# Recurrence steps spaced by other QUOTA numbers in a two-layer macaron kernel

## The chip, the cores and the metric

The kernel runs on one core of a Trainium2 chip. The metric is the device time of one execution in microseconds (us). TensorE is called PE in the profile, VectorE DVE, ScalarE ACT, GpSimd POOL and SyncE SP. PE's clock is granted at one of two levels, 2.4 GHz (shown as 1.00) or 1.2 GHz (0.50).

## What the reference computes

The input is x of shape (4, 1024, 128). Six blocks are added to it one after the other, each on a layer norm of x:

```
x = x + 0.5 * L0_ffn(layernorm(x))    # causal attention over 4 entries + 8 experts, top 2
x = x + L0_attn(layernorm(x))         # hierarchical attention, 16 heads
x = x + 0.5 * L0_ffn(layernorm(x))
x = x + 0.5 * L1_ffn(layernorm(x))    # binarised 128 -> 512 -> 128, gelu
x = x + L1_attn(layernorm(x))         # a recurrence with 32 states, then an MLP 128 -> 512 -> 128
x = x + 0.5 * L1_ffn(layernorm(x))
```

The recurrence in L1_attn runs over all 1024 positions, for the 4 entries at once:

```
def step(state, inp):
    xb_t, xd_t = inp
    state = jnp.tanh(state @ A.T + xb_t)
    out = state @ C.T + xd_t
    return (state, out)
```

## The kernel before

The sequence of 1024 positions is cut into 8 groups of 128 positions. There are three phases: the first expert block (`causal_moe_ffn`), the hierarchical attention, and `ffn_and_recurrence` (line 822), which computes the last four blocks together. Only the last one is touched. It begins to run recurrence steps at 960 us of the span.

In `ffn_and_recurrence` each engine has a program of its own, written out by Python loops, and they meet by semaphores. The loop over g from -1 to 8 (line 1257 for PE) is a pipeline; I call one turn of it a pass. Pass g works on group G = g + 1 in the expert block (`experts`, line 1164) and in the first binarised MLP (k = "a"), on group h = g - 1 behind the recurrence (the mix `p_mix`, the MLP "r" and the second binarised MLP "z"), and it runs the recurrence of group g between all this. The end of a pass is `p_input(G)` (line 1144), which writes the input part of the next group's recurrence, and then the next pass starts with its head: with `dense` set, the up products of expert 0 (`e_up`, line 1084), four transposes (`p_turn1`, line 1018), the mix (lines 1155 and 1158, the first with only 32 rows of the array) and the up products of expert 1, and no step between them. Behind the head come the down products of expert 0 (line 1109). A second dense stretch stands in the middle of the pass, at the start of `second` (line 1201). The router's four products (line 1068) come ahead of it in passes up to 5 (pass 6 has none, since no group is left for the experts); they write 8 columns each.

A recurrence step (line 992) is one f32 product of 32 states for 4 entries, which the trace shows as two MATMUL records, and a tanh on ScalarE (line 1287), for which the next step waits. Every other product is shown as two records too, so a row "x2" is one product; a transpose (line 1018) is one record. PE keeps count of the work that it has put out, in ns that the author wrote beside each kind, and places a step by this rule (lines 996 to 1009):

```
def spend(ns):
    if dense[0]:
        return
    ...
    credit[0] += ns
    if credit[0] >= quota[0] and scanned[0] < limit[0]:
        step()
        credit[0] = min(credit[0] - quota[0], quota[0])
```

A down product counts 245, half an up product 470, a transpose 150, a router product 200. `quota[0]` is `QUOTA[g]` (line 1261). What is left of the pass's 128 steps is issued in a row at its end, by `pause(128)` (line 1272). PE records after how many steps each result is issued and needed, and ScalarE's program (`between`, line 1291) places its tanhs around its gelus and copies by these counts. VectorE's, GpSimd's and SyncE's orders don't depend on them.

Of the kernel before, what the change touches and what calls it, by code (L numbers as in the profile page):

```python
# [821 lines left out]
def ffn_and_recurrence(nc, S, out, s_store, tag):  # L822
# [8 lines left out]
    with ExitStack() as ctx:  # L831
# [98 lines left out]
        with nc.Block() as block:  # L930
# [46 lines left out]
            def _(pe):  # L977
# [279 lines left out]
                for g in range(-1, GROUPS + 1):  # L1257
                    G, h = g + 1, g - 1
                    limit[0] = 128 * min(max(g + 1, 0), GROUPS)
                    credit[0] = 0.0  # L1260
                    quota[0] = QUOTA[g]
                    if G < GROUPS:
# [365 lines left out]


DBG = False  # L1630
QUOTA = {-1: 0.0, 0: 400.0, 1: 400.0, 2: 400.0, 3: 400.0, 4: 400.0, 5: 380.0, 6: 350.0, 7: 100.0, 8: 0.0}

# [948 lines left out]
```

## Time and profile before

| | us |
|---|---|
| median of 3 runs | 1860.77 (1860.73 to 1862.9) |
| the profiled execution | 1860.73 |
| its span, first to last instruction | 1858.9 |
| PE busy | 1632.0 (88%) |
| DVE busy | 983.1 (53%) |
| ACT busy | 825.6 (44%) |
| POOL busy | 193.4 (10%) |

The span is what the trace covers; the execution's time is 1.8 us longer. The mean granted PE clock over the span is 0.885. The page's digits show a row of 40 slices of 46.5 us each; the last phase begins at the 21st.

### The profile page before, as it was taken

How to read it: one execution, taken by the hardware profiler on the slowest of the kernel's cores; microseconds unless marked ns; L12 is line 12 of the kernel's file. 1: busy time of each engine (PE TensorE's matmuls, PEld its weight loads, DVE VectorE, ACT ScalarE, POOL GpSimd, SP SyncE). 2: the span in 40 equal slices, each digit the busy share in tenths (PEclk: the TensorE clock that was granted, in tenths of full speed). 3: DMA queues.
4: the chain of work that ended last, by engine and by line, in shares of the span. 5: the costliest groups of instructions: out<-in, count | busy, mean ns of one | idle time of the engine just before them, and what ended most of it. 6: DMA issues, size and time to landing. Idle time of an engine off the chain costs nothing.

```text
span 1858.9 us, 35078 instructions
## 1 busy us (share of the span) xinstructions
PE 1632.0 (88%) x13496; PEld 1199.2 (65%) x13496; DVE 983.1 (53%) x2976; ACT 825.6 (44%) x2353; POOL 193.4 (10%) x313
## 2 busy tenths in 40 slices
PE   4898899586988869968879899999999999999876
PEld 3666677356757558567756567676676767767555
DVE  5678675487688787877543243433434332322202
ACT  2444554465656646643433334443444444434321
POOL 2221120100001001002111010011010100000000
PEclk8999999797988979979888598989989898999656
DMA  7000000000000000000000000000000000000000
GB/s 187 1 1 1 1 1 1 1 2 2 2 2 2 2 2 2 1 2 2 1 1 1 1 1 1 6 1 7 1 1 7 1 7 1 7 1 1 6 7 6
DMA packets 12071, 13.02 MB, mean 7 GB/s; under 512 B 1712, under 2 KB 10704, under 8 KB 11344
## 3 DMA queue, kind: packets, MB, share of 16 engines
q1 hardware_dynamic: 11904, 10.77, 2.2%
q8 instruction: 107, 1.75, 0.4%
q14 instruction: 60, 0.49, 0.1%
HBM read 8.67 MB, written 2.10 MB: 6 GB/s over the span
## 4 chain that ended last, share of the span: by engine, by line
issue 47%; POOL 3%; POOLq 2%; PE 1%; DVE 0%; DVEq 0%
POOL att_big L747 1%; POOL r_root_p L954 0%; POOL r_root_r L954 0%; POOLq L953 0%; POOL r_root_a L954 0%; POOL r_root_z L954 0%; PE r_up L1084 0%; POOLq L738 0%; POOLq L730 0%; PE r_down L1136 0%; POOL r_roots L946 0%; POOLq L736 0%; POOLq L945 0%; POOLq L732 0%; POOLq L734 0%
## 5 line engine op out<-in xcount | busy, mean ns | idle before, releaser
L1287 ACT ACTIVATE r_state<-r_scan 32x4 f32<-32x4 f32 x1024 | 170.5, 167 | 503.7 <-PE r_scan L992 492.9
L992 PEld LDWEIGHTS r_scan<-r_state,rnnA 128*32 128x32 f32 x2048 | 150.9, 115 | 242.8 <-ACT r_state L1287 136.1
L992 PE MATMUL r_scan<-r_state,rnnA 128*32 128x4 f32 x2048 | 240.1, 188 | 30.5 <-ACT r_state L1287 30.5
L1486 DVE SCALAR_TENSOR_TENSOR x_all<-r_down,r_weight,x_all 128x128 f32<-128x128 f32 x256 | 72.1, 345 | 279.8 <-PE r_down L1109 279.8
L1109 PE MATMUL r_down<-moe,r_hT 128*128 128x128 f32 x1024 | 206.0, 321 | 0.0
L1084 PE MATMUL r_up<-r_x2T,moe 128*128 128x256 f32 x512 | 171.5, 440 | 3.6 <-ACT r_hT L1359 3.2
L1109 PEld LDWEIGHTS r_down<-moe,r_hT 128*128 128x128 f32 x1024 | 151.3, 206 | 6.8
L2240 DVE TENSOR_TENSOR att_big<-at_ring,att_big 128x512 f16<-128x512 f32 x192 | 124.1, 686 | 46.0 <-ACT att_big L1892 45.3
L331 PEld LDWEIGHTS f_down<-moe,f_hT 128*128 128x128 f32 x1024 | 126.1, 195 | 31.2 <-issue 25.7
L1892 ACT ACTIVATE att_big<-at_ring 128x512 f16<-128x512 f32 x192 | 111.4, 596 | 65.5 <-PE at_ring L2043 63.3
L331 PE MATMUL f_down<-moe,f_hT 128*128 128x128 f32 x1024 | 127.5, 279 | 3.5 <-ACT f_hT L218 3.5
L322 PE MATMUL f_up<-f_x2T,moe 128*128 128x512 f32 x256 | 122.0, 603 | 5.5 <-ACT f_hT L218 5.5
L2043 PE MATMUL at_ring<-at_keys,att_M 128*128 128x512 f16 x384 | 105.6, 395 | 15.9 <-DVE at_coarse_q L2227 9.1
L533 DVE SCALAR_TENSOR_TENSOR x_all<-f_down,f_weight,x_all 128x128 f32<-128x128 f32 x256 | 71.9, 344 | 69.9 <-PE f_down L331 69.8
L218 ACT ACTIVATE f_hT<-f_up 128x512 f32<-128x512 f32 x128 | 75.3, 596 | 65.8 <-PE f_up L322 64.5
L1084 PEld LDWEIGHTS r_up<-r_x2T,moe 128*128 128x128 f32 x512 | 88.3, 203 | 12.9 <-ACT r_hT L1359 5.9
L1359 ACT ACTIVATE r_hT<-r_up 128x256 f32<-128x256 f32 x256 | 91.0, 374 | 11.1 <-PE r_up L1084 11.0
L2340 DVE SCALAR_TENSOR_TENSOR att_big<-at_ring,att_big 128x512 f16<-128x512 f32 x128 | 81.4, 683 | 21.7 <-ACT att_big L1936 21.2
L2136 PE MATMUL at_s<-att_Nhi,att_big 128*128 128x128 f16 x1024 | 91.3, 219 | 0.0
L2062 PEld LDWEIGHTS at_s<-at_keys,att_big 128*128 128x128 f16 x768 | 63.8, 97 | 37.7 <-DVE att_big L2240 22.5
L2136 PE MATMUL at_s<-att_Nlo,att_big 128*128 128x128 f16 x512 | 87.5, 219 | 0.0
L2062 PE MATMUL at_s<-at_keys,att_big 128*128 128x16 f16 x768 | 71.4, 171 | 18.2 <-DVE att_big L2240 18.2
(332 smaller groups left out, 2976.2 us busy)
## 6 DMA issues: line engine op xcount, KB each, us to landing
x_all<-in_x SPq DMA_DIRECT2D x8, 256.0 KB, 7.6
moe<-in_moe SPq DMA_DIRECT2D x2, 1024.0 KB, 10.1
out<-x_all SPq DMA_DIRECT2D x8, 256.0 KB, 2.3
att_big<-in_att_wq SPq DMA_DIRECT2D x1, 512.0 KB, 7.2
att_big<-in_att_wk SPq DMA_DIRECT2D x1, 512.0 KB, 9.1
att_big<-in_att_wv SPq DMA_DIRECT2D x1, 512.0 KB, 11.0
att_big<-in_att_wo SPq DMA_DIRECT2D x1, 512.0 KB, 10.9
bin<-in_bin SPq DMA_DIRECT2D x2, 256.0 KB, 4.5
```

The costliest lines, as they stand in the source:

```text
L322: nc.tensor.matmul(up[c % UP_RING][:, :], w1[:, c * 128:(c + 1) * 128], x2T[b][:, :], start=True, stop=True).then_inc(s_up, 1)
L331: last = nc.tensor.matmul(down[e % 2][:, s * 128:(s + 1) * 128], hT[c % H_RING][:, s * 128:(s + 1) * 128], w2[:, c * 128:(c + 1) * 128], s ...
L992: nc.tensor.matmul(at(scan[b][0:STATE, :], t), rnnA[:, :], last, start=False, stop=(t == 127), skip_group_check=True).then_inc(s_step, 1)
L1084: ins = nc.tensor.matmul(up[u % 2][:, half], weights, rhs[:, half], start=(j == 0), stop=True, skip_group_check=True)
L1109: ins = nc.tensor.matmul(down[e % 2][:, s * 128:(s + 1) * 128], hT[c % H_RING][:, s * 128:(s + 1) * 128], w2[:, c * 128:(c + 1) * 128], st ...
L1287: nc.scalar.activation(at(state[b][0:STATE, :]), at(scan[b][0:STATE, :]), ACT.Tanh).then_inc(s_tanh, 1)
L1359: nc.scalar.activation(hT[c % H_RING][:, half], up[u % 2][:, half], ACT.Gelu_apprx_tanh).then_inc(s_h, 1)
L1892: nc.scalar.activation(XH[c % 2][:, :, h, :], ring[n % RING][:, :].rearrange("p (q i) -> p q i", i=BLK), ACT.Copy).then_inc(s_xhi, 1)
L2043: last = nc.tensor.matmul(ring[n % RING][:, :], att[w][:, h * D:(h + 1) * D], src(lo), start=(i == 0), stop=(i == 2))
L2062: nc.tensor.matmul(o, lh, keys[:, blk, 0, :], start=True, stop=False)
L2136: last = nc.tensor.matmul(sbk[t % 2][:, 0:D], y[t % 2][:, h, :], att[w][:, h * D:(h + 1) * D], start=(h == 0 and n == 0), stop=(h == HEADS ...
L2240: dve.tensor_tensor(XL[c % 2][:, :, h, :], ring[n % RING][:, :].rearrange("p (q i) -> p q i", i=BLK), XH[c % 2][:, :, h, :], ALU.subtract) ...
```

## The change

Six of the ten numbers of QUOTA are raised: by 30 for passes 1 to 4, by 25 for pass 5, by 30 for pass 6 and by 60 for pass 7. With a larger number PE puts out more of its other work between two steps.

```diff
-QUOTA = {-1: 0.0, 0: 400.0, 1: 400.0, 2: 400.0, 3: 400.0, 4: 400.0, 5: 380.0, 6: 350.0, 7: 100.0, 8: 0.0}
+QUOTA = {-1: 0.0, 0: 400.0, 1: 430.0, 2: 430.0, 3: 430.0, 4: 430.0, 5: 405.0, 6: 380.0, 7: 160.0, 8: 0.0}
```

The order of PE at the end of pass 1 (r_scan is written by steps; line 1136 is a down product of the MLP "z", line 1146 the input product, line 1084 the head of pass 2):

```order
-L1136 MATMUL r_down<-bin,r_h_post 128x128
-L992 MATMUL r_scan<-r_state,rnnA 32x4
-L1136 MATMUL r_down<-bin,r_h_post 128x128 x2
-L992 MATMUL r_scan<-r_state,rnnA 32x4
 L1146 MATMUL r_scan<-r_nT_p,rnnB 32x512
-L992 MATMUL r_scan<-r_state,rnnA 32x4 x3
+L992 MATMUL r_scan<-r_state,rnnA 32x4 x10
 L1084 MATMUL r_up<-r_x2T,moe 128x256 x4
 L1018 MATMUL front<-ident,att_big 128x128 x4
```

Seven steps more stand in a row ahead of the head (in passes 1 to 4; from 4 to 8 in pass 5, and from 6 to 10 in pass 6), and as many fewer between the products of the pass.

The order of PE behind the head, at the down products of expert 0 in pass 2 (the same in passes 1 to 4):

```order
 L1109 MATMUL r_down<-moe,r_hT 128x128 x2
 L992 MATMUL r_scan<-r_state,rnnA 32x4
-L1109 MATMUL r_down<-moe,r_hT 128x128
-L992 MATMUL r_scan<-r_state,rnnA 32x4
-L1109 MATMUL r_down<-moe,r_hT 128x128 x2
-L992 MATMUL r_scan<-r_state,rnnA 32x4
-L1109 MATMUL r_down<-moe,r_hT 128x128
+L1109 MATMUL r_down<-moe,r_hT 128x128 x2
+L992 MATMUL r_scan<-r_state,rnnA 32x4
+L1109 MATMUL r_down<-moe,r_hT 128x128 x2
```

The third and fourth step move back by one down product each. The counts of PE's products are the same in both kernels, and DVE, POOL and SP have the same order.

## Rows read from the trace of the kernel before

**Rows 1.** The page: PE's busy time, and its 40 slices.
```profile
PE 1632.0 (88%) x13496; PEld 1199.2 (65%) x13496; DVE 983.1 (53%) x2976; ACT 825.6 (44%) x2353; POOL 193.4 (10%) x313
...
PE   4898899586988869968879899999999999999876
```

**Rows 2.** Window of pass 2: length, busy PE, PEld, DVE, ACT, POOL, clock, DMA.
```profile
1184.30:1297.80 113.50, 112.37 (x664) 79.22 (x664) 44.27 (x166) 47.19 (x199) 13.93 (x23) 0.92 0.01 4
```

**Rows 3.** PE timeline in pass 3: start, length, instruction, in brackets idle before.
```profile
1341.40 0.23 PE L992 MATMUL r_scan<-r_state,rnnA 128*32 128x4 f32 x2
1341.56 0.71 PE L1109 MATMUL r_down<-moe,r_hT 128*128 128x128 f32 x4
1342.20 0.23 PE L992 MATMUL r_scan<-r_state,rnnA 128*32 128x4 f32 x2
1342.35 0.49 PE L1109 MATMUL r_down<-moe,r_hT 128*128 128x128 f32 x2
1342.77 0.23 PE L992 MATMUL r_scan<-r_state,rnnA 128*32 128x4 f32 x2
```

**Rows 4.** PE timeline, a row of ten steps in pass 0.
```profile
1018.25 0.23 PE L992 MATMUL r_scan<-r_state,rnnA 128*32 128x4 f32 x2
...
1020.66 0.23 PE L992 MATMUL r_scan<-r_state,rnnA 128*32 128x4 f32 x2 [0.26 <-ACT r_state L1287]
1021.14 0.27 PE L992 MATMUL r_scan<-r_state,rnnA 128*32 128x4 f32 x2 [0.26 <-ACT r_state L1287]
1021.67 0.27 PE L992 MATMUL r_scan<-r_state,rnnA 128*32 128x4 f32 x2 [0.26 <-ACT r_state L1287]
```

**Rows 5.** PE timeline in pass 3, steps at the low clock.
```profile
1351.13 0.27 PE L992 MATMUL r_scan<-r_state,rnnA 128*32 128x4 f32 x2
...
1352.05 0.27 PE L992 MATMUL r_scan<-r_state,rnnA 128*32 128x4 f32 x2
```

**Rows 6.** Windows of pass 0: row of ten steps, what follows, head of pass 1.
```profile
1018.30:1021.00 2.70, 1.31 (x13) 0.78 (x12) 2.38 (x12) 0.91 (x6) 0.01 (x1) 1.00 0.00 0
...
1023.50:1063.70 40.20, 34.53 (x152) 21.84 (x152) 10.74 (x51) 11.84 (x55) 4.27 (x9) 0.50 0.00 1
...
1068.90:1073.50 4.60, 4.60 (x24) 3.62 (x23) 1.45 (x5) 0.00 (x0) 0.00 (x0) 1.00 0.00 0
```

**Rows 7.** Windows: behind pass 6's row of six, behind pass 1's and pass 5's.
```profile
1721.10:1724.10 3.00, 1.46 (x14) 0.92 (x13) 0.69 (x1) 1.00 (x6) 0.00 (x0) 1.00 0.31 87
1724.30:1742.60 18.30, 13.95 (x78) 9.57 (x77) 4.56 (x15) 4.66 (x28) 1.21 (x2) 0.50 0.00 1
...
1176.40:1184.00 7.60, 7.60 (x41) 6.11 (x40) 1.65 (x6) 2.66 (x6) 0.00 (x0) 1.00 0.11 35
...
1619.50:1630.00 10.50, 9.73 (x51) 6.99 (x51) 2.82 (x7) 3.49 (x11) 0.00 (x0) 1.00 0.09 26
```

**Rows 8.** PE timeline, the heads of pass 1 and of pass 2.
```profile
1063.76 3.78 PE L1084 MATMUL r_up<-r_x2T,moe 128*128 128x256 f32 x8
...
1068.33 0.70 PE L1155 MATMUL turn<-rnnC,r_state 32*128 32x128 f32 x2
...
1176.41 1.99 PE L1084 MATMUL r_up<-r_x2T,moe 128*128 128x256 f32 x8
...
1178.77 0.48 PE L1155 MATMUL turn<-rnnC,r_state 32*128 32x128 f32 x2
```

**Rows 9.** PE timeline, the dense stretch in the middle of pass 3.
```profile
1356.48 3.11 PE L1084 MATMUL r_up<-r_nT_r,mlp 128*128 128x256 f32 x8
```

**Rows 10.** Windows of pass 3: behind the router, and from 1358.9.
```profile
1345.40:1358.80 13.40, 13.40 (x48) 9.07 (x48) 1.85 (x6) 4.62 (x17) 0.00 (x0) 0.50 0.00 0
...
1358.90:1362.00 3.10, 3.10 (x23) 2.93 (x23) 0.59 (x3) 2.42 (x5) 0.00 (x0) 0.99 0.00 0
```

**Rows 11.** PE timeline in pass 1, an up product of expert 2.
```profile
1079.11 0.70 PE L1084 MATMUL r_up<-r_x2T,moe 128*128 128x256 f32 x2 [0.52 <-ACT r_hT L1359]
```

**Rows 12.** PE timeline, the head of pass 3, up products of expert 1.
```profile
1293.82 3.36 PE L1084 MATMUL r_up<-r_x2T,moe 128*128 128x256 f32 x8
```

## The prediction

> **What bounds the kernel now.** I read the page first [rows 1]: TensorE (PE) is busy 88% of 1858.9 us, no other engine over 53%, and the reader is to see that the PE slices between the 22nd and the 37th all read 8 or 9. That is the last phase, where the change lies. Then the windows by pass of the main loop [rows 2]: in pass g=2, 1184.3 to 1297.8, PE is busy 112.4 of 113.5 us, and the other passes from 1 to 5 are like it. So about 1 us of a pass is idle, and the time is the length of PE's own list of work, at the clock it is granted. VectorE (44.3 us) and ScalarE (47.2 us) are busy under 45% there and only matter where PE waits for them. Three things set the length: what the PE work itself costs, what a recurrence step costs at the place it stands, and the clock.
>
> A pass of the loop has 128 recurrence steps of one group to place. Each is a small PE product (two MATMUL records, 4 columns) and then a tanh on ScalarE, on which the next step depends. `spend` puts a step in after about QUOTA ns of other work, and what is left over is issued in a row at the end of the pass by `pause(128)`.
>
> **What the change does.** The order shows that no product is added or removed. In passes 1 to 4 the row of steps behind the input product grows from 3 to 10, in pass 5 from 4 to 8, in pass 6 from 6 to 10. So 4 x 7 + 4 + 4 = 36 steps leave their places between other products and stand in a row. QUOTA for pass 7 goes from 100 to 160, but every piece of work there that `spend` counts is charged 150 or more, with credit carried over, and its order is unchanged; its price is nothing. VectorE, GpSimd and SyncE keep their order; ScalarE's tanhs move with the steps.
>
> **Step 1: a step between other work costs 0.34 us.** In [rows 3], from step to step there are 0.57 us with one down product (a row of x2) and 0.80 us with two (x4). So a product is 0.23 and the step 0.57 - 0.23 = 0.34 us. The tanh's answer is hidden: PE does not stand still before these steps.
>
> **Step 2: a step in a row costs 0.48 us, or 0.53 at the low clock.** In [rows 4], the row of ten steps of pass 0, PE idles 0.26 us before each for the tanh of r_state. From the 1st at 1018.25 to the 6th at 1020.66 there are 5 x 0.48; from 1021.14 to 1021.67 there are 0.53, because the clock fell there. With a fall after 2.8 us (step 3 below) six of the ten steps are at 0.48 and the rest at 0.53. Added in each of passes 1 to 4: steps 4 to 10, that is 3 x 0.48 + 4 x 0.53 = 3.56, less 7 x 0.34 = 2.38: +1.18. Pass 5, steps 5 to 8: 2 x 0.48 + 2 x 0.53 - 4 x 0.34 = +0.66. Pass 6, steps 7 to 10: 4 x 0.53 - 1.36 = +0.76. Together 4.7 + 0.7 + 0.8 = **+6.1 us**. Bounds: a step taken away can have cost at most what it costs in a row, which makes the term 0 (at the low clock it is dearer than 0.34: one product and a step take 0.92 us instead of 0.57 [rows 5]); the upper end is 36 x (0.53 - 0.34) = 6.8.
>
> **Step 3: ten steps in a row cost the clock, and the next pass begins at half speed.** This is the largest term, and no single row of the stretch changed shows it, so I take it from stretches that are like it. For: in pass 0 the row of ten steps begins at 1018.25 with the clock at 2.4 GHz (granted 1.00 up to 1021.0), and behind that, over 1023.5 to 1063.7, it is 0.50, that is 1.2 GHz; the spacing of the steps dates the fall to 1021 [rows 4, 6]. PE was never idle for longer than 0.26 us there; it did steps alone for 2.8 us and the clock fell. In pass 6 there are six steps in a row from 1721.1; granted is 1.00 to 1724.1 and 0.50 from 1724.3 [rows 7], a fall 3.1 us after the first of them. Against: a row of 3 or 4 steps (1.3 to 1.8 us) does not do it: granted is 1.00 over 1176.4 to 1184.0, behind pass 1, and over 1619.5 to 1630, which holds pass 5's row of 4 [rows 7]. The new rows last 10 x 0.48 = 4.8 us and 8 x 0.48 = 3.8 us, both longer than either of the two that fell. So I expect a fall at the end of each of passes 1 to 6. Behind pass 6 it falls already.
>
> What follows is the dense head of the next pass: four up products (a row of x8), four turns, the mix, four up products, all without steps. Pass 1's head is the twin: entered after a row of steps with the clock at 0.50, its up products start at 1063.76 and take 3.78, the mix starts at 1068.33: 4.57 us for up products and turns. With the clock up, behind pass 1, the up products start at 1176.41 and take 1.99, the mix starts at 1178.77: 2.36 us [rows 8]. The difference is 2.2 us, and the clock is back at 1.00 from 1068.9 [rows 6], 5 us after the head began; what stood between is unbroken work of large products. So a fall costs **2.2 us** x 5 heads (of passes 2 to 6) = **+11.0 us**. Bounds: in the dense stretch in the middle of pass 3 the low clock ended 2.4 us after it began (1356.48 to 1358.9) [rows 9, 10], which at half speed loses 1.2 us, so 6 for five; without any fall it is 0. Upwards I allow half as much again as the twin, 1.5 x 11.0 = 16.5.
>
> Here a rule speaks against me. The Trainium skill, "TensorE: Matmul & The Clock Gate", section "HAM oscillation — how this bites in real kernels", reduces the matter to keeping long idle gaps out of PE. By it a row of steps with gaps of 0.26 us would leave the clock alone, and the sum would lack the 11.0. The trace disagrees in pass 0, where the clock fell in just such a row; but it is one kernel's record, and this is rival B.
>
> **Step 4: first products of a pass.** Behind the head come eight down products of expert 0. Today steps stand after the 2nd, 4th, 5th and 7th; changed, after the 2nd, 4th, 6th and 8th. ScalarE does a gelu behind each tanh, and the second up product after it waits for them: PE idles 0.52 us there in pass 1 (the row at 1079.11) [rows 11]. The tanh of the fourth step comes one product (0.23 us) later, and what waits for its gelu with it: 4 x 0.2 = **+0.9 us** for passes 1 to 4; between 0 and 4 x 0.5 = 2. No other wait of PE for another engine stands in passes 1 to 5, and I price none.
>
> **The sum.** 6.1 + 11.0 + 0.9 = +18.0 us on the profiled execution's own 1860.73 us (span 1858.9 and 1.8 around it; the median of the three runs is 1860.77, the same): 1878.7. I say **1878 us**, +0.9%. Bounds together: 0 + 0 + 0 and 6.8 + 16.5 + 2 = +25.
>
> **Rivals.**
> A. The forecast, all five heads at the low clock at first. Own range 1871 to 1884. Chance 0.60.
> B. The rows do not bring the clock down, or in one or two passes only (the fall depends on more than their length). Then steps 2 and 4 are left: 6.1, less 0.05 x 18 for steps that stay at 0.48, + 0.9 = +6.1: 1867; each head that does fall adds 2.2. For: only two rows are known to have brought a fall, and behind one of them light work followed, not dense. Against: both long rows did, and no long row did not. Chance 0.17.
> C. Faster. At each router the clock falls today as well: granted is 0.50 for 13.4 us in pass 3 [rows 10], in the other four likewise, in and behind a stretch of light products, and pass 6 has no router and no such fall. A stretch with one product between steps takes 0.92 instead of 0.57 us [rows 3, 5], so 13.5 us at the low clock do what 13.5 x 0.57 / 0.92 = 8.4 us would: 5.1 us lost each. Fewer steps between products make PE's work richer, and the clock may hold through some of the five routers of passes 1 to 5. Against it: the router's own lines still hold two steps (one after its first product, one after its fourth, instead of after the second and fourth), so the light stretch is no shorter, and it fell there five times of five. It decides from two routers saved without the new falls (1867 - 10 = 1857), or from four with them (1878 - 20 = 1858). Chance 0.07; all five saved without falls would be 1841.
> D. No measurable difference: B with one router saved (1862), or A with three. Chance 0.08.
> E. Worse than A: the dense head does not bring the clock back, because the mix in its middle is light (the clock fell in it once, in pass 3's head: 3.36 us at 1293.82 for up products that take 1.99 with the clock up [rows 8, 12]). Then a pass crawls as pass 0 did, at 0.50 over 40 us [rows 6], which at the ratio above loses 15 us: 1893 for one pass. Chance 0.08.
>
> **From cases to numbers.** What can be told from no change is 0.2% (3.7 us). Faster C 0.07; same D 0.08; slower A + B + E 0.85. The range from 1864 to 1888 takes in A and B, leaves out C, part of D, and most of E.
>
> **What would show it.** In the changed profile: steps in a row at the end of passes 1 to 5 ten (or eight) with 0.26 us before each; steps between products still 0.34. Granted clock 0.50 in the last third of the row and some 3 to 6 us of each head; the first up products there 3.6 us instead of 1.8. Passes 2 to 6 longer by 3 to 4 us, pass 1 by 1.4 (its head follows pass 0, which is unchanged). The routers' falls as now. I am wrong if the granted clock stays at 1.00 through the long rows (B), if it holds through the routers (C), or if the interleaved part shrinks by more than 0.34 us for each step taken out, which would mean that steps cost more there than [rows 3] show.

## The result and the profile after

| | before | after |
|---|---|---|
| median, us | 1861.38 (4 runs, 1860.73 to 1862.9) | 1903.26 (4 runs, 1902.25 to 1904.59) |
| ratio | 1 | 1.0224, 95% interval 1.0206 to 1.0242 |
| the profiled execution | 1860.73 | 1904.7 |
| its span | 1858.9 | 1902.8 |
| PE busy | 1632.0 | 1664.9 |
| mean granted clock | 0.885 | 0.866 |

The change costs 42 us, 2.2%. The direction was forecast; 1878 and the range up to 1888 were not enough.

The page of the kernel after, to hold against [rows 1]: its span, PE's busy time, PE's slices and the granted clock in tenths.

```profile
span 1902.8 us, 35078 instructions
...
PE 1664.9 (87%) x13496; PEld 1220.0 (64%) x13496; DVE 983.0 (52%) x2976; ACT 825.8 (43%) x2353; POOL 193.2 (10%) x313
...
PE   4899999587969969877899899999999999999886
...
PEclk8999999798979979887896798989985688999756
```

The counts of instructions are the same as before, VectorE and ScalarE are busy for the same time, and PE is busy 33 us longer with the same products. The last line says where: two slices of 47.6 us, the 31st and 32nd (1427 to 1522 us), read 5 and 6. Seven numbers of QUOTA differ, but PE's order from the first step of pass 7 on is the same in both kernels, so six passes are changed. Their windows (length, busy time of PE, PEld, DVE, ACT and POOL, granted clock) show which one it is:

```profile
1076.50:1187.70 111.20, 107.86 (x663) 76.59 (x662) 44.19 (x167) 47.09 (x199) 13.89 (x23) 0.95 0.01 3
1187.70:1304.10 116.40, 113.06 (x665) 80.03 (x664) 44.27 (x166) 47.11 (x199) 12.73 (x21) 0.91 0.01 3
1304.10:1417.10 113.00, 109.66 (x663) 77.81 (x662) 44.29 (x166) 47.21 (x199) 12.05 (x21) 0.94 0.01 3
1417.10:1563.80 146.70, 143.35 (x660) 98.29 (x660) 40.99 (x150) 47.25 (x199) 9.76 (x15) 0.67 0.01 2
1563.80:1675.80 112.00, 110.20 (x652) 78.45 (x651) 38.45 (x144) 44.44 (x192) 6.26 (x11) 0.91 0.01 3
1675.80:1770.40 94.60, 92.03 (x593) 64.92 (x592) 25.48 (x84) 39.12 (x181) 3.62 (x6) 0.99 0.01 4
...
1402.40:1415.90 13.50, 12.99 (x40) 9.62 (x40) 1.81 (x8) 3.00 (x8) 0.00 (x0) 0.50 0.00 1
1416.10:1422.70 6.60, 5.56 (x36) 4.08 (x36) 3.21 (x13) 3.02 (x12) 1.21 (x2) 1.00 0.00 1
1422.90:1508.00 85.10, 85.10 (x317) 56.59 (x317) 19.75 (x63) 24.45 (x104) 4.48 (x6) 0.50 0.00 0
```

Before, the passes took 110.2, 113.5 [rows 2], 111.7, 111.4, 109.7 and 94.0 us. Pass 4 alone is 35 us longer. The last three rows take it apart: low clock in the row of steps and the head, 6.6 us at 2.4 GHz, and then 85 us at 1.2 GHz with PE busy all the time, up to the dense stretch in the middle of the pass. The step before that fall is in the timeline of PE (start, length, instruction, idle before), at the end of pass 3's row, and where pass 4 begins:

```profile
1401.78 0.23 PE L992 MATMUL r_scan<-r_state,rnnA 128*32 128x4 f32 x2 [0.26 <-ACT r_state L1287]
...
1403.49 3.78 PE L1084 MATMUL r_up<-r_x2T,moe 128*128 128x256 f32 x8
...
1413.70 3.03 PE L1084 MATMUL r_up<-r_x2T,moe 128*128 128x256 f32 x8
...
1418.70 0.23 PE L992 MATMUL r_scan<-r_state,rnnA 128*32 128x4 f32 x2
1418.85 0.71 PE L1109 MATMUL r_down<-moe,r_hT 128*128 128x128 f32 x4
1419.49 0.23 PE L992 MATMUL r_scan<-r_state,rnnA 128*32 128x4 f32 x2
1420.24 0.70 PE L1084 MATMUL r_up<-r_x2T,moe 128*128 128x256 f32 x2 [0.52 <-ACT r_hT L1359]
...
1422.39 0.84 PE L1084 MATMUL r_up<-r_x2T,moe 128*128 128x256 f32 x2 [0.52 <-ACT r_hT L1359]
1423.17 0.27 PE L992 MATMUL r_scan<-r_state,rnnA 128*32 128x4 f32 x2
1423.37 1.22 PE L1084 MATMUL r_up<-r_x2T,moe 128*128 128x256 f32 x2
```

Two waits of 0.52 us for gelus stand within 2.2 us. The second is the one of [rows 11]; the first was 0.10 us before. Just behind the second the clock falls: the next up product but one takes 1.22 instead of 0.70 us. From there on it is light and heavy products with a step between, and no dense stretch that would bring the clock back, for 80 us.

**The whole difference, sorted.** Passes 1 to 6 are 43.4 us longer (693.9 in the windows, 650.5 before). I cut each at its row of steps and its head:

- rows: first to last step, 10 steps take 4.3 to 4.5 us (0.94 with 3), the 8 of pass 5 3.35 (1.42), the 10 of pass 6 4.44 (2.38). Added 17.7 us; 36 steps fewer between products at 0.35 give back 12.6. Net +5.1.
- heads, last step of the row to first step of the next pass: 8.02 to 11.92, 9.69 to 11.38, 8.02 to 13.82, 7.58 to 12.24, 7.58 to 10.94 us. +19.4.
- the first stall of passes 1 to 4: the idle time shown is 0.52 instead of 0.10, but the product that waits, the first up product behind the head, starts 3.13 us after the pass's first step instead of 2.91, since the list of work ahead of it ends otherwise. That is 0.22 a pass: +0.9.
- the clock between products: before, the low stretches behind the routers were 67.4 us in sum; now there are 13.6 in pass 2, 13.7 in pass 5 and the 85.1 of pass 4, none in passes 1 and 3. That is 45 us more, at the loss of 38% worked out in the prediction +17.1.

5.1 + 19.4 + 0.9 + 17.1 = 42.5. The pieces close to within 1 us of the difference. Pass by pass they do so less well: what is left for the clock in pass 4 is 29.5 us for 72 us more at 1.2 GHz, that is 41%, because an up product and a step lose more (1.35 us instead of 0.78) than the product and step of the 38%.

The last steps of pass 2's and pass 4's rows and the first up products behind them show that the clock did not always fall inside the row:

```profile
1292.68 0.22 PE L992 MATMUL r_scan<-r_state,rnnA 128*32 128x4 f32 x2 [0.26 <-ACT r_state L1287]
1292.84 3.55 PE L1084 MATMUL r_up<-r_x2T,moe 128*128 128x256 f32 x8
...
1551.68 2.99 PE L1084 MATMUL r_up<-r_x2T,moe 128*128 128x256 f32 x8
```

A step of 0.22 us is one at 2.4 GHz (0.27 at the low clock). After the first step of the row the fall came at 2.3, 4.7, 3.4, 5.3 and 3.7 us in passes 1 to 5. In passes 1 and 3 that is inside the row, in 2, 4 and 5 some 0.2 to 0.8 us into the head.

### The profile page after: what moved, and what is told of

Same layout as the page of the kernel before. It is cut to its first block, busy times and chain, and to the rows that moved or that the text cites. A ratio compares the mean times of both kernels' runs of the same rounds, so it can differ in the third digit from the quotient of the medians.

```text
span 1902.8 us, 35078 instructions
## 1 busy us (share of the span) xinstructions
PE 1664.9 (87%) x13496; PEld 1220.0 (64%) x13496; DVE 983.0 (52%) x2976; ACT 825.8 (43%) x2353; POOL 193.2 (10%) x313
## 4 chain that ended last, share of the span: by engine, by line
issue 48%; POOL 3%; POOLq 2%; PE 1%; DVE 0%; DVEq 0%
POOL att_big L747 1%; POOL r_root_r L954 0%; POOL r_root_p L954 0%; POOLq L953 0%; POOL r_root_a L954 0%; POOL r_root_z L954 0%; POOLq L738 0%; PE r_up L1084 0%; POOLq L730 0%; PE r_down L1136 0%; POOL r_roots L946 0%; POOLq L736 0%; POOLq L945 0%; POOLq L732 0%; POOLq L734 0%
## 5 line engine op out<-in xcount | busy, mean ns | idle before, releaser
L1084 PE MATMUL r_up<-r_x2T,moe 128*128 128x256 f32 x512 | 192.0, 486 | 5.3 <-ACT r_hT L1359 5.3
L1892 ACT ACTIVATE att_big<-at_ring 128x512 f16<-128x512 f32 x192 | 111.4, 596 | 65.8 <-PE at_ring L2043 63.6
L1084 PEld LDWEIGHTS r_up<-r_x2T,moe 128*128 128x128 f32 x512 | 99.3, 226 | 17.5 <-ACT r_hT L1359 7.1
```

Source lines behind the costliest of these rows:

```text
L1084: ins = nc.tensor.matmul(up[u % 2][:, half], weights, rhs[:, half], start=(j == 0), stop=True, skip_group_check=True)
L1892: nc.scalar.activation(XH[c % 2][:, :, h, :], ring[n % RING][:, :].rearrange("p (q i) -> p q i", i=BLK), ACT.Copy).then_inc(s_xhi, 1)
```

## The experiments

Where a kernel was measured once, its time is one execution's; the runs of before beside them gave 1858.1 to 1863.3. "Pass 4's fall" is the long stretch at the low clock.

**1. Was it the stall?** `credit4` puts back the place of two steps behind pass 4's first down products, nothing else.

```diff
-                    credit[0] = 0.0
+                    credit[0] = 70.0 if g == 4 else 0.0
```

> The kernel after, with one thing put back: in pass 4 alone the credit starts at 70, so that the steps behind the first down products stand after the 2nd, 4th, 5th and 7th product again; nothing else on PE moves, and pass 4's row of ten steps and pass 3's row stay. Theory 1 (the two stalls of 0.52 us within 2.2 us at the start of pass 4 made a light stretch there, the clock fell at 1422.8 and stayed low for 85 us until the dense stretch): the first stall goes back to 0.10 us, the clock holds, pass 4 takes 115 us or less instead of 146.7, the whole 1903 - 32 = about 1871 us. Rival (the long row of pass 3 is the cause: the clock came back only 6.8 us before it fell again and would have fallen anyway): pass 4 stays near 146, the whole about 1902.

Measured: 1868.46 us, 35 us less than the kernel after, by two steps that moved by one product. Pass 4 is 31 us shorter, and pass 5 another 6, where the router brought no fall this time. The timeline of credit4 at the place, and its windows from the row ahead to the router and behind it:

```profile
1415.65 0.22 PE L992 MATMUL r_scan<-r_state,rnnA 128*32 128x4 f32 x2
...
1418.56 0.70 PE L1084 MATMUL r_up<-r_x2T,moe 128*128 128x256 f32 x2
...
1420.71 0.70 PE L1084 MATMUL r_up<-r_x2T,moe 128*128 128x256 f32 x2 [0.52 <-ACT r_hT L1359]
```

```profile
1401.00:1414.40 13.40, 12.89 (x40) 9.56 (x39) 1.76 (x8) 3.00 (x8) 0.00 (x0) 0.50 0.00 1
...
1414.50:1462.00 47.50, 46.88 (x299) 32.24 (x297) 21.18 (x70) 20.34 (x94) 5.70 (x8) 1.00 0.00 1
1462.40:1475.80 13.40, 13.40 (x49) 9.28 (x48) 1.68 (x5) 5.11 (x17) 0.00 (x0) 0.50 0.00 1
```

The first wait is 0.10 us again (too short for the bracket), the clock holds for 47.5 us, pass 4 takes 115.5 us. The row of pass 3 was still ten long, and the clock had fallen in it as before. So that row is not enough for pass 4's fall. Nor did another moment help: in both kernels the clock came back 1.1 us ahead of pass 4's first step (at 1416.0 for 1417.10, and here at 1414.5 for 1415.65).

`row3` leaves pass 4 as it is and shortens the row ahead of it (QUOTA[3] = 400).

> The kernel after with QUOTA[3] back at 400: pass 3 ends in a row of three steps instead of ten; pass 4 is as in the kernel after, with its two stalls. Theory 1: the trigger, the two stalls, is still there, but it now meets another moment of the clock's, since all of pass 4 begins some 3 us earlier; it may fall or not, and pass 4 takes 113 or 146. Rival (the long row of pass 3 is the cause): no fall at the start of pass 4, it takes 113, the whole about 1867 us. With either, pass 3 loses the fall in its row: the row and the head after it take about 1.2 + 2.2 us less.

Measured: 1873.40 us; pass 4 takes 117.2 us with both stalls of 0.52 in place and no fall at its start. Taken alone this would have spoken for the rival. Without the long row the head of pass 4 ran at 2.4 GHz all through (8.02 us). So the two stalls are not enough either: it takes both, the low clock in the head ahead and the stalls behind it.

`credit_all` puts the steps back in passes 1 to 4.

> The kernel after with the credit starting at 70 in each of passes 1 to 4, so that the steps behind the first down products stand after the 2nd, 4th, 5th and 7th again in all four. Theory 1 (stalls at the start of a pass): the first stall of these passes goes from 0.52 to 0.10 us, 0.42 x 3 = 1.3 us less than the 1868.5 of the kernel that has it in pass 4 alone: 1867, plus or minus one fall at a router (5 us), and no stretch of 85 us. Rival (the start of pass 4 was one accident among equals): another pass falls at its start, 1900.

Measured: 1867.38 us. Stalls of 0.10 and 0.52 us, no long fall.

`gelu_after` removes the stalls from the other side. It keeps PE's order and lets ScalarE do the copies and gelus of a head before the pass's first tanh:

```diff
+        head = {("h", USE["e", g, c], j) for g in range(2, GROUPS) for c in range(4) for j in range(2)}
+        head |= {("turn1", g + 2) for g in range(2, GROUPS)}
...
                 def between(*key):
-
+                    if key in head and done[0] == issued[key]:
+                        return
```

> The kernel after with ScalarE's order changed at the heads of passes 1 to 6: the two copies of the first turn and the gelus of chunks 2 and 3 come ahead of the pass's first tanh, where ScalarE idles some 4 us in the kernel before, instead of one behind each of the first tanhs. PE's order is that of the kernel after. Theory 1 (the two stalls of 0.52 us make the light stretch at which the clock falls in pass 4): both stalls go in all passes, 1 us each, and pass 4's 85 us at the low clock go: 1903 - 32 - 4 = about 1867. Rival (PE's own order there, steps after each second product, is light enough to bring the clock down): pass 4 stays near 146 and the whole near 1899.

Measured: 1854.38 us, below the kernel before, with the change's own QUOTA. No wait of PE for a gelu is left in the timeline at the start of pass 4:

```profile
1405.91 0.71 PE L1111 MATMUL r_down<-moe,r_hT 128*128 128x128 f32 x4
1406.55 0.23 PE L994 MATMUL r_scan<-r_state,rnnA 128*32 128x4 f32 x2
1406.71 0.70 PE L1086 MATMUL r_up<-r_x2T,moe 128*128 128x256 f32 x2
1407.34 0.23 PE L994 MATMUL r_scan<-r_state,rnnA 128*32 128x4 f32 x2
```

It came out 13 us better than I had written. The 4 us of the stalls were in that already; what I had not forecast is that of the five routers only pass 5's still brought a fall, and that the heads lost less.

Pass 2 of this kernel gives a second comparison at the moment of the long fall. Its first step is at 1186.49, 1.1 us after the clock came back, the PE order is that of the kernel after, and the stalls are gone. The clock holds:

```profile
1171.90:1185.30 13.40, 12.94 (x38) 9.66 (x39) 1.86 (x9) 4.24 (x11) 0.00 (x0) 0.50 0.00 0
1185.50:1240.00 54.50, 54.50 (x346) 37.87 (x345) 22.96 (x74) 23.75 (x109) 5.66 (x8) 1.00 0.00 1
...
1186.49 0.22 PE L994 MATMUL r_scan<-r_state,rnnA 128*32 128x4 f32 x2
```

So PE's order, with a step behind each second product, does not bring the clock down at this moment without the waits.

**2. Luck of alignment or the change?** One to four products more behind the first input product, read by nobody, shift the start of the phase by 0.44 us each and leave its order. The shift does not stay that small, as pass 0 meets the clock differently too: with none to four products it takes 114.1, 115.5, 114.3, 118.9 and 115.6 us in the kernel after.

```diff
+                    if g == -1:
+                        for _ in range(4):
+                            nc.tensor.matmul(scan[1][:, 0:256], w1[:, 0:128], w1[:, 0:256], start=True, stop=True)
```

> The kernel after with four more products (128x256) on PE behind the first input product, about 1.8 us, read by nobody; everything in the recurrence phase begins about 1.8 us later, in the same order. If the big loss hangs on how light stretches meet the clock's own moments, pass 4 no longer takes 146 us but about 113 (or another pass does), and the whole moves by tens of us in either direction: 1870, or again 1900 by another pass. If it belongs to the order as such, the whole is 1903 + 1.8 = 1905 and pass 4 takes 146 again.

> The kernel before with the same four products more. If the time hangs on how light stretches meet the clock's moments, it moves by several us beyond the 1.8 added (a router's fall of 5 us saved, or a fall more), so anything from 1850 to 1900; the start of a pass with one stall of 0.10 and one of 0.52 us should hold the clock more surely than that of the kernel after. If it does not, 1861.4 + 1.8 = 1863.

> The kernel after with two more products behind the first input product, 0.9 us instead of the 1.8 that were tried. Those came out at 3.3 us more before pass 1, since pass 0 left the low clock later, and pass 4 fell again. Theory 1 with alignment: if pass 1 now starts at another moment of the clock's, the falls change, and pass 4 does not take 146 us (1870), or the loss of some 32 us moves to another pass. If the order of the kernel after were enough for the 85 us, pass 4 takes 146 again and the whole 1904.

> The kernel after with one product more behind the first input product, 0.45 us. If alignment makes most of the extra loss, it lies between 1868 and 1904; a return to 1878 or less says that pass 4's fall needs a narrow match. If the change as such costs 42 us: 1904.

> The kernel after with three products more, 1.3 us. The same alternatives: about 1870 to 1880 where pass 4's start does not meet the clock badly, 1904 where it does.

> The kernel before with one product more, 0.45 us. Shifts of this kind have moved it by 11 us; with stalls of 0.10 and 0.52 us at the starts of passes it should not meet the 85 us: 1850 to 1866. If it does meet them (1890), the before kernel is as exposed as the after kernel.

> The kernel before with two products more, 0.9 us: 1850 to 1866 by the same reasons, 1890 by the rival. The mean over the shifts of after, less the mean over the shifts of before, should come to +15 to +25 if the steps and the heads cost what was forecast.

| products more | before | after | long fall in after |
|---|---|---|---|
| 0 | 1861.38 | 1903.26 | pass 4 |
| 1 | 1866.24 | 1901.82 | pass 3 |
| 2 | 1859.68 | 1877.61 | none |
| 3 | not run | 1905.37 | pass 1 |
| 4 | 1850.99 | 1907.04 | pass 4 |

The windows of the kernel with three more, the first of them at the end of the head, show the same picture in another pass:

```profile
1075.90:1079.10 3.20, 3.20 (x9) 2.57 (x10) 1.70 (x7) 0.00 (x0) 0.00 (x0) 0.50 0.00 0
...
1080.30:1086.00 5.70, 4.67 (x32) 3.28 (x30) 3.07 (x12) 3.01 (x12) 0.47 (x1) 1.00 0.01 1
1086.20:1171.20 85.00, 85.00 (x316) 56.45 (x316) 19.69 (x62) 24.29 (x104) 4.49 (x6) 0.50 0.00 1
```

Four of five alignments of the kernel after have the long fall, none of the four of the kernel before. `late_after` came out as its own rival had it: pass 4 takes 146.7 us again. Less 0.44 us for each product, the means are 1898.1 and 1858.8, so over these alignments the change costs about 39 us (38 over the four that both kernels have) and not the +15 to +25 I still expected ahead of the last of these runs. Only the alignment with two products gives the 1878 of the forecast, and it is the one without the long fall. The rival in `late_before` and `late1_before` (the kernel before as exposed) didn't come in any of them.

Which pass falls is a matter of moments, and the profiles show which moment. In all four long falls the clock was low in the head and came back 1.1 to 1.2 us ahead of the pass's first step; then it fell 5.7 to 5.8 us after that step, some 0.4 us behind the second wait. The same two waits of 0.52 us stand in 30 passes of eight kernels (the five alignments of after, `credit4`, `row3`, `fill_after`). In the 26 that have no long fall the clock had come back less than 0.8 us or more than 5 us ahead. Two passes had the 1.1 us without both waits, pass 4 of `credit4` and pass 2 of `gelu_after`, and both held. So the match is narrow for a single pass, and yet four alignments of five have a pass that meets it.

Shifts alone move the kernel before between 1851 and 1866, mostly by routers' falls that come or stay away. A comparison of two such kernels at one alignment carries that much.

**3. Do rows of steps bring the clock down?** `fill_after` puts a product that nobody reads behind each step of the rows in passes 1 to 6.

```diff
-                    for _ in range(min(n, limit[0] - scanned[0])):
+                    count = min(n, limit[0] - scanned[0])
+                    if count and 1 <= turn_of[0] <= 6:
+                        pe.wait_ge(s_qkv, ONE + NB * min(turn_of[0] + 3, GROUPS))
+                    for _ in range(count):
                         step()
+                        if 1 <= turn_of[0] <= 6:
+                            nc.tensor.matmul(front[:, 0:128], w1[:, 0:128], w1[:, 0:128], start=True, stop=True)
```

> The kernel after with a filler product (128x128, two records, read by nobody) behind each step of the rows at the ends of passes 1 to 6. Theory (a row of steps alone is light work and brings the clock down, which costs the head that follows): granted 1.00 through the rows and heads, the rows cost 0.57 a step instead of 0.48 (58 steps: +5 us), the heads take 7.9 us again, about 2 us less each in five; with pass 4's fall gone or not by alignment: 1903 - 6 = 1897 or 1865. Rival (the fall comes from waiting for tanhs, however much else is done): the clock still falls in the rows, and the fillers only cost their 5 us.

Measured: 1863.44 us. Row and head behind pass 1, in the timeline and in windows:

```profile
1175.05 0.23 PE L992 MATMUL r_scan<-r_state,rnnA 128*32 128x4 f32 x2
1175.20 0.49 PE L1014 MATMUL front<-moe 128*128 128x128 f32 x2
1175.62 0.22 PE L992 MATMUL r_scan<-r_state,rnnA 128*32 128x4 f32 x2
...
1177.24 1.89 PE L1090 MATMUL r_up<-r_x2T,moe 128*128 128x256 f32 x8
```

```profile
1171.50:1177.00 5.50, 5.15 (x38) 3.81 (x36) 0.70 (x2) 1.50 (x9) 0.00 (x0) 1.00 0.17 48
1177.00:1185.00 8.00, 8.00 (x42) 6.40 (x42) 1.92 (x9) 2.66 (x6) 0.00 (x0) 1.00 0.00 0
```

A step still waits on its tanh, now under the filler, at 0.57 us instead of 0.48, and the granted clock stays at 1.00 through row and head. The heads take 8.24, 9.92, 8.24, 7.80 and 7.80 us, as before the change but for the first filler (the 9.92, like the 9.69 before, holds a fall behind the mix). So the chain of tanhs as such does not bring the clock down; what does is what PE does in a bare row, a tiny product and 0.26 us idle in turn. The filler puts in work and takes away the idle time at once, so this run does not tell the two apart; the routers do, where PE was not idle. Rival B is out by the kernel after itself, where all five rows brought a fall. By the rule that the prediction weighed (the Trainium skill, "TensorE: Matmul & The Clock Gate", section "HAM oscillation — how this bites in real kernels": keep long idle gaps out of PE) the clock would have stayed up in these rows; the trace of the kernel after disagrees, with gaps of 0.26 us between tiny products.

**4. The routers.** `router_before` is the kernel before with the router's four products put one by one behind the half up products of expert 7.

```diff
...
+                            spend(470)
+                            s = 2 * (c % 2) + j
+                            ins = nc.tensor.matmul(turn[:, s * EXPERTS:(s + 1) * EXPERTS],
+                                                   x2T[(g + 1) % 2][:, s * 128:(s + 1) * 128], wrouter[:, :],
+                                                   start=True, stop=True)
...
-                        if e == 5 and back:
-                            p_router(g + 1)
```

> The kernel before with the router's four products placed one by one behind the half up products of expert 7 instead of in a block ahead of them; the work is the same. Theory (light stretches bring the clock down): no fall at the routers of passes 1 to 5, low stretches of 10 to 17 us gone, about 5 us saved each: 1862 - 20 to 25 = about 1840. Rival (the falls there come from something else, such as the length of unbroken work since the last dense stretch): the falls stay, 1862.

Measured: 1839.62 us. Its passes 1 to 5:

```profile
1076.00:1182.00 106.00, 104.75 (x663) 74.06 (x662) 44.02 (x165) 47.10 (x199) 11.61 (x20) 1.00 0.01 4
1182.00:1294.00 112.00, 110.87 (x665) 78.49 (x664) 44.44 (x169) 47.18 (x199) 13.93 (x23) 0.94 0.01 4
1294.00:1400.20 106.20, 104.96 (x664) 74.14 (x664) 44.11 (x165) 47.12 (x199) 11.47 (x19) 1.00 0.01 3
1400.20:1506.00 105.80, 104.56 (x661) 73.68 (x660) 41.17 (x151) 47.13 (x199) 9.35 (x14) 1.00 0.01 3
1506.00:1611.00 105.00, 104.23 (x650) 75.02 (x650) 38.30 (x144) 44.40 (x192) 6.06 (x10) 0.97 0.01 4
```

Three of five now keep 1.00 from end to end. Pass 2 still falls, and pass 5 for a shorter time, so the theory holds without being complete. The low stretches of passes 1 to 5 are 20 us instead of 71; at the loss of 38% that is 19 of the 21 us gained. This is rival C's mechanism, reached by moving the router instead of the steps, and its price was right (5.5 us each in passes 3 and 4). The kernel was run at one alignment only, and a shift alone has given the kernel before 10 us.

**5. The change where the clock is held better.** `best1` is `router_before` with ScalarE's early gelus; `best1_430` the same with the changed QUOTA.

> The kernel before with the router's products between the half up products (1839.6 by itself) and ScalarE's early copies and gelus at the heads. The clock's theory: 0.6 us of stalls less in each of passes 2 to 5 at least, and fewer light stretches: 1839.6 - 2.5 = 1837. If the stalls of 0.10 and 0.52 us were hidden elsewhere, 1840.

> The same as best1 but with the QUOTA numbers of the kernel after; the heads then have no stall in either, and the routers don't bring the clock down. What is left of the change is the price of 36 steps in a row instead of between products (+6.1 by the prediction) and the falls behind the long rows (+2.2 a head by the prediction; by the pass lengths of the kernel after it is nearer 1 to 2): best1 + 6 to 17. If the change's loss was nothing but pass 4's fall, best1 + 0 to 3.

Measured: 1841.54 us (1840.64 to 1843.12) and 1850.43 (1850.43 to 1851.12), ratios to the kernel before 0.9895 (0.9878 to 0.9911) and 0.9944 (0.9927 to 0.9961). `best1` missed its 1837: passes 1, 2 and 3 each fell for 10 us near the router again; taking the stalls away did not pay by itself. Without stalls at the starts of passes, then, the change costs 8.9 us at this alignment, of the size of the +6 of its steps and a few falls. That is inside the 6 to 17 expected and far from 42.

**6. A version that beats both.** `best2` adds a filler of 160 columns behind the bare steps of passes 0, 6 and 7, `best3` only in pass 0, `best4` is `best3` without the early gelus.

> best1 with a filler product of 160 columns behind each bare step of passes 0, 6 and 7 (not in the last row of all). Theory (rows of steps alone cost the clock for what follows): the 55 us at the low clock of pass 0 and most of the 90 of passes 6 and 7 go; a bare step takes about 0.63 instead of 0.53 (some 65 steps, +6), other work there, some 60 us at the low clock, gives back 38%, about -20: 1823. If the fillers cost more than they hold, 1843.

> best2 with fillers in the rows of pass 0 alone, none in passes 6 and 7. Pass 0 keeps its 102.7 us, and what follows pass 6 goes back to about 133: 1832.6 - 13 = 1820.

> best3 without ScalarE's early copies and gelus: stalls of 0.10 and 0.52 us in passes 1 to 4 come back, 4 x 0.6 = 2.5 us, if the clock holds as well: 1822. If a fall at the start of a pass comes back with them, 1850.

Measured: `best2` 1832.64 us (0.9847, 0.9831 to 0.9864), `best3` 1817.71 (0.9772, 0.9754 to 0.9789), `best4` 1828.01 (0.9824, 0.9807 to 0.9842). The windows of `best3` for pass 0, passes 1 to 6, and the rest:

```profile
960.30:1063.00 102.70, 101.11 (x628) 70.82 (x626) 35.31 (x142) 41.80 (x184) 11.18 (x19) 0.98 0.00 1
1063.00:1680.00 617.00, 612.75 (x3882) 434.68 (x3880) 237.69 (x876) 270.89 (x1163) 57.09 (x93) 1.00 0.01 3
1680.00:1815.00 135.00, 100.44 (x500) 72.07 (x500) 22.16 (x66) 34.42 (x162) 4.82 (x8) 0.60 0.02 6
```

Pass 0 went from 114.1 to 102.7 us with more work in it, since of its 58 us at the low clock 3 are left. In passes 6 and 7 the fillers cost 13 us more than they gave, where I had expected a gain; the clock was low there for as long as without them. `best4` adds to the case against the stalls: with them passes 1 to 6 take 629 us instead of 619, about 4 by the waits themselves (passes 1, 2 and 4 are 0.95 us longer each) and the rest by two falls more (in passes 3 and 5).

## Why the prediction was wrong, step by step

- **What bounds the kernel** held: PE's list of work at the clock granted. No other engine's time changed.
- **Steps 1 and 2** (a step between products 0.34, in a row 0.48 or 0.53, +6.1) held: +5.1 by the trace, with ten steps in 4.3 to 4.5 us.
- **Step 3** had the mechanism right, and the size was short. All five heads ran at the low clock at first, as forecast, but only two were entered with it: the falls came 2.3 to 5.3 us after the row's first step, not at 2.8, and three of them in the first 0.8 us of the head. (The comparison of the new rows' whole lengths with the 2.8 and 3.1 us of the two old ones was not of like with like: those are times up to the fall, and pass 0's row is ten steps long too.) The heads cost 19.4 us, 3.9 each, not 11.0, and more than the bound of 16.5. The twin that I took (4.57 against 2.36 us for the first half of a head) stopped at the mix, where its clock came back. In the heads of passes 4 and 5 it stayed low through the mix (up to 1416.0 in pass 4's), and in those of passes 2, 3 and 6 it fell again at the mix, so that the second four up products ran at the low clock too: 3.53 us at 1183.80 where they take 1.89 in pass 2's head before the change. I knew the light mix only as rival E's.
- **Step 4** is the step that failed, and by what it left out. Its own price was right: the first up product comes 0.22 us later, +0.9 in sum. But the wait shown in front of it went from 0.10 to 0.52 us, and the two waits together made the start of a pass so light that the clock, which had come back 1.1 us before, fell there with nothing dense behind it for 80 us. That is +31 us in one pass (146.7 against 115.5 in `credit4`), and the sum had it at nothing. I had listed stalls and the clock as separate terms and never asked what a stall does to the clock, although the same text says that light stretches cost it. Runs `credit4`, `credit_all` and `gelu_after` each take the stall away and with it the long fall.
- **Rival E** (a pass that crawls at the low clock) is what happened, with the chance 0.08, the wrong trigger (the mix) and 15 us for 40 us of crawling, where the stretch from the start of a pass to the middle lasts 85. The dense head did bring the clock back, and it fell again 6.8 us later.
- **Rival C** happened in part: passes 1 and 3 kept the clock through the router, 9 us saved by the loss rate of the prediction. That made the sum look better than its parts.
- **The range** ended at 1888 because E was left out of it for its small chance. Four alignments of five lie above.

What stays open: why just that distance, 1.1 us from the clock's return to the pass's first step, is the bad one. The runs show that it is, in four passes against 26, and not what else would be.

## What to carry to other kernels

Where a kernel keeps PE busy but with much small work, price an edit by the granted clock first: ask for each stall and each row of tiny products not how long it is but whether it makes its surroundings light, and how far away the next dense stretch is that brings the clock back. Two half-microsecond waits ahead of 80 us without such a stretch cost 31 us in one pass here, while the same two waits cost no clock in 26 other passes. And compare two versions at several small shifts in time before believing a per cent.

## What the runs showed of the hardware

A fall of PE's clock is not tied to PE being idle. Around the router in pass 3 of the kernel before, PE was busy all the time at 2.4 GHz, and from 1345.4 on the clock is 0.50 [rows 10]:

```profile
1342.00:1345.20 3.20, 3.20 (x28) 2.71 (x26) 1.26 (x5) 0.94 (x5) 0.00 (x0) 1.00 0.01 3
```

Tiny products with short idle times between them are enough as well. In the row behind pass 1 of the kernel after, PE idled 0.26 us before each step, and its spacing went from 0.48 to 0.53 us at 1173.7, within 2.4 us of the row's first step at 1171.34. A filler of 0.23 us a step kept the clock at 2.4 GHz.

At the low clock, work of one or two products between steps never brought it back on its own in passes 1 to 6: the long stretches last 85.1, 85.0 and 84.5 us in three kernels, each ended by unbroken products in the middle of the pass.

The moments of the clock's changes belong largely to the program. Four executions of the kernel after lie within 2.3 us, with a mean granted clock of 0.866 in each, although one more small product changes where the 85 us stand. The kernel before varied more: seven executions from 1858.1 to 1863.3 us at 0.884 to 0.887.
